# ScalarE scales probability rows ahead of their turn; values of two heads summed into one strip; division and turns behind the value products dropped

### Which function is being tuned?

```python
attn = softmax(q @ k.T * scale); out = attn @ v                  # self, per head
scores = einsum('bhsd,bhnd->bhsn', Q, K) / SCALE                 # cross
topk_scores, topk_indices = top_k(scores, 32)
context = softmax(topk_scores) @ V[topk_indices]
y = t + sum_e(w[e] * (silu(t @ ew1[e] + eb1[e]) @ ew2[e] + eb2[e]))   # w: softmax of the top 2
x = layernorm(x + self(x)); x = layernorm(x + cross(x, ctx)); x = layernorm(x + y)
```

### What was edited?

Weights of the top 32 are now normalised before the turn. The sum of the 32 exponentials comes from a small exp of the 32 found scores with its accumulator; GpSimd inverts it, ScalarE scales the row of exponentials by it, and GpSimd multiplies the row by `left`, in which found places hold -2^96. That factor reaches all weights; the copy behind the value product takes it out by its scale. Places not found keep their score as a factor, smaller by about 2^96. In self attention the exp accumulates its own sum and GpSimd divides the rows. The value product of a head gives 16 rows; two heads share a strip of 32 rows, each with zero columns in the other's place, and both accumulate. So the result lies with features on partitions, and goes straight to the output projection. The core of the diff:

```diff
+            slots = values.rearrange("p (m w) -> p m w", w=HW)
+            heads = src.rearrange("p (m e d) -> p m e d", e=2, d=HD)
+            nc.scalar.activation(slots[:, :, 0:HD], heads[:, :, 0, :], ACT.Copy)
+            return nc.scalar.activation(slots[:, :, QUAD:HW], heads[:, :, 1, :], ACT.Copy)
+
+        def window(h):
+
+            first = HW * (h // 2) + HD * (h % 2)
+            return slice(first, first + QUAD)
+
+        def bank_order(g):
+
+            return sorted(SELF_ORDER[GROUP * g:GROUP * g + GROUP])
...
-            def keep_top(seq, s):
+                nc.gpsimd.tensor_tensor(nmax[p][:, :], top[p][:, :, 0], minus_one[:, :], ALU.mult).then_inc(nmax_ready, 1)
+
+            def invert_sums(seq, s):
 
                 p = (seq.par + s) % 2
-                for j in range(2):
-                    pool.wait_ge(e_left_ready, seq.at(TILES, 2 * s + j + 1))
-                    nc.gpsimd.tensor_tensor(e_all[p][:, j, :], e_all[p][:, j, :], e_left[:, j, :], ALU.subtract)\
-                        .then_inc(p_ready, 1)
+                pool.wait_ge(den_ready, seq.at(TILES, 2 * s + 2))
+                nc.gpsimd.tensor_tensor(rden[p][:, :], den[p][:, :], minus_one[:, :], ALU.pow).then_inc(rden_ready, 1)
+
+            def keep_top(seq, s, j):
+
+                p = (seq.par + s) % 2
+                pool.wait_ge(all_taken, seq.at(TILES, 2 * s + j + 1))
+                pool.wait_ge(scaled, seq.at(TILES, 2 * s + j + 1))
+                nc.gpsimd.tensor_tensor(e_all[p][:, j, :], e_all[p][:, j, :], left[p][:, j, :], ALU.mult)\
+                    .then_inc(p_ready, 1)
+
+            def norm_self(A, g):
+
+                n = min(TILES, GROUP * g + GROUP) - GROUP * g
+                at = slice(GROUP * g, GROUP * g + n)
+                is_drained(pool, f"g{g % 2}", A, f"sc{g}")
+                nc.gpsimd.tensor_tensor(rden_self[:, at], den_self[:, at], minus_one[:, 0:1].to_broadcast([P, n]), ALU.pow)\
+                    .then_inc(rden_self_ready, 1)
+                pool.wait_ge(rden_self_ready, A.at(4, g + 1))
+                nc.gpsimd.tensor_tensor(e_self[:, at, :], e_self[:, at, :],
+                                        rden_self[:, at].unsqueeze(2).to_broadcast([P, n, T]), ALU.mult).then_inc(p_self_ready, 1)
...
+                    last_pair = (C, PAIRS - 1) if s == 0 else (B, s - 1)
+                    if last_pair[0]:
+                        invert_sums(*last_pair)
+                        keep_top(*last_pair, 0)
                     if B:
                         negate_max(B, s)
+                    if last_pair[0]:
+                        keep_top(*last_pair, 1)
...
-                    if s == 2 and D_:
-                        for e in range(SILU_FIRST, NE):
-                            gate_hidden(D_, e)
+                    if s == 2:
+                        if D_:
+                            gate_hidden(D_, SILU_FIRST)
+                            gate_hidden(D_, SILU_FIRST + 1)
+                        if A:
+                            norm_self(A, 0)
+                            norm_self(A, 1)
+                        if D_:
+                            for e in range(SILU_FIRST + 2, NE):
+                                gate_hidden(D_, e)
+                        if A:
+                            norm_self(A, 2)
+                            norm_self(A, 3)
...
-            def exp_left(seq, s):
+            def sum_top(seq, s):
                 p = (seq.par + s) % 2
                 for j in range(2):
-                    act.wait_ge(all_taken, seq.at(TILES, 2 * s + j + 1))
-                    wait(act, p_ready, seq.at(TILES, 2 * s + j - 1))
-                    nc.scalar.activation(e_left[:, j, :], left[p][:, j, :], ACT.Exp, bias=nmax[p][:, j:j + 1])\
-                        .then_inc(e_left_ready, 1)
+                    act.wait_ge(all_found, seq.at(TILES, 2 * s + j + 1))
+                    nc.scalar.activation(e_top[:, j, :], top[p][:, j, :], ACT.Exp, bias=nmax[p][:, j:j + 1],
+                                         accum_out=den[p][:, j:j + 1]).then_inc(den_ready, 1)
+
+            def scale_all(seq, s):
+                p = (seq.par + s) % 2
+                act.wait_ge(rden_ready, seq.at(PAIRS, s + 1))
+                for j in range(2):
+                    act.wait_ge(s_drained[j], seq.at(PAIRS, s + 1))
+                    nc.scalar.activation(e_all[p][:, j, :], e_all[p][:, j, :], ACT.Copy, scale=rden[p][:, j:j + 1]).then_inc(scaled, 1)
...
+                    last = nc.scalar.activation(e_self[:, at, :], banks[which][0][:, T * n:T * n + T],
+                                                ACT.Exp, bias=nmax_self[:, at:at + 1], accum_out=den_self[:, at:at + 1])
...
+                        sum_top(*last_pair)
+                        scale_all(*last_pair)
...
-                            evacuate("z", C, "pv", [(oT[:, :], z_ps[:, 0:HG * T])])
+                            is_filled(act, "z", C, "pv")
+                            nc.scalar.activation(attT[:, :, :], two(z_ps), ACT.Copy, scale=-1.0 / MARK).then_inc(z_drained, 1)
...
-                    dve.wait_ge(dve_step, found[j])
-                    ins = nc.vector.match_replace(left[p][:, j, :], topn[:, j, :], left[p][:, j, :], LOWEST)
+                    if k == ROUNDS - 1:
+                        dve.wait_ge(all_found, B.at(TILES, 2 * s + j + 1))
+                    else:
+                        dve.wait_ge(dve_step, found[j])
+                    ins = nc.vector.match_replace(left[p][:, j, :], best[j], left[p][:, j, :], -MARK)
...
-            def normalize(which, seq, use):
-
-                src, _, _, drained = banks[which]
-                is_filled(dve, which, seq, use)
-                heads = src[0:T, 0:NH * QUAD].rearrange("p (h v) -> p h v", h=NH)
-                link(nc.vector.reciprocal(rden[:, :], heads[:, :, HD]))
-                nc.vector.tensor_tensor(att[:, :].rearrange("p (h d) -> p h d", h=NH), heads[:, :, 0:HD],
-                                        rden[:, :].unsqueeze(2).to_broadcast([T, NH, HD]), ALU.mult).then_inc(drained, 1)
...
+                pe.wait_ge(p_self_ready, A.at(4, g + 1))
+                for n, t in enumerate(bank_order(g)):
+                    last = nc.tensor.transpose(banks[which][0][0:T, P * n:P * n + P], e_self[:, SELF_ORDER.index(t), :], ident[:, :])
...
+            def pv(C, c, odd):
+
+                for n in range(KCH):
+                    for q in range(QUADS):
+                        h = HPC * c + 2 * q + odd
+                        last = nc.tensor.matmul(z_ps[QUAD * q:QUAD * q + QUAD, T * c:T * c + T],
+                                                vx[C.par][:, VW * n:VW * n + VW][:, window(h)], pT[:, n, T * h:T * h + T],
+                                                start=(not odd and n == 0), stop=(odd and n == KCH - 1))
...
-            def heads_back(dst):
-
-                for g in range(HG):
-                    last = nc.tensor.transpose(dst[0:T, P * g:P * g + P], oT[:, T * g:T * g + T], ident[:, :])
...
-                            turn(g2, att).then_inc(g2_filled, 1)
...
-                            self_pv(A)
+                            self_probs(A, 2)
+                            self_probs(A, 3)
...
+                            self_pv(A)
...
-                            turn(g0, att).then_inc(g0_filled, 1)
```

More of the change, by code:

```diff
@@ L23 @@
 ROUNDS = TOPK // 8
-HV = HD + 1
 QUAD = 32
 QUADS = P // QUAD
-HG = NH // QUADS
-SPILL = QUAD - HV
+HEADS2 = NH // 2
+HW = QUAD + HD
+VW = HEADS2 * HW
 PARTS = 3
@@ L35 @@
 LOWEST = -3.0e38
-G0_USES = ["qk", "sc0", "sc2", "pt0", "pt2", "pv", "aoT", "k0", "v01"]
-G1_USES = ["v", "sc1", "sc3", "pt1", "pt3", "ao", "proj", "k1", "x1T", "q", "v2"]
-G2_USES = ["coT", "x2T", "up0", "up2", "up4", "up6"]
+MARK = 2.0 ** 96
+G0_USES = ["qk", "sc0", "sc2", "pt0", "pt2", "pv", "k0", "v01"]
+G1_USES = ["v", "sc1", "sc3", "pt1", "pt3", "proj", "k1", "x1T", "q", "v2"]
+G2_USES = ["x2T", "up0", "up2", "up4", "up6"]
 SELF_ORDER = [0, 7, 1, 8, 2, 9, 5, 12, 4, 11, 3, 10, 6, 13]
 TILE_ORDER = [0, 2, 4, 6, 1, 5, 3, 10, 8, 12, 7, 9, 11, 13]
-Z_USES = ["pv", "co", "wo", "r1", "up1", "up3", "up5", "up7"]
+Z_USES = ["pv", "wo", "r1", "up1", "up3", "up5", "up7"]
 Y_USES = ["logits", "wT", "wbcA", "wbcB", "y"]
@@ L134, in decoder_kernel @@
         q_self, kT_self, q_cross = (sb(n, [P, DC, T]) for n in ("q_self", "kT_self", "q_cross"))
-        v_s = sb("v_s", [T, NH * HV + SPILL])
+        v_s = sb("v_s", [T, VW])
         qd_self = sb("qd_self", [P, DC, SLOTS, T])
@@ L139, in decoder_kernel @@
         pT_self = sb("pT_self", [T, ROWS])
-        rden, att = sb("rden", [T, NH]), sb("att", [T, D])
+        den_self, rden_self = sb("den_self", [P, TILES]), sb("rden_self", [P, TILES])
         attT = sb("attT", [P, DC, T])
@@ L146, in decoder_kernel @@
         kT = [sb(f"kT{p}", [P, DC, NK]) for p in range(2)]
-        vx = [sb(f"vx{p}", [KC, KCH * NH * HV + SPILL]) for p in range(2)]
-        oT = sb("oT", [P, HG * T])
```

(107 more changed lines are left out.)

26 lines of the change are left out of this document (1 added, 25 removed).

### Where does the old version spend its time?

The page is one execution under the profiler, slowest core; times in us unless marked ns, Lnnn a source line. Parts: engine busy times, 40 slices in busy tenths (PEclk is TensorE's granted clock), DMA queues, the critical chain, the costliest instruction groups (busy, mean ns, idle before and its releaser), DMA issues.

```text
span 1148.2 us, 25135 instructions
## 1 busy us (share of the span) xinstructions
PE 1063.4 (93%) x8626; PEld 849.5 (74%) x8626; DVE 1025.3 (89%) x3157; ACT 799.6 (70%) x1983; POOL 515.3 (45%) x774
## 2 busy tenths in 40 slices
PE   7678799999999999999999999999999999989797
PEld 6445587878777777777878787877777787767685
DVE  1799999999999999999999999999999999999310
ACT  3345587786968687786968777686968778685632
POOL 2323245373545445363544536354544536344323
PEclk9768899999999999999999999999999999999899
DMA  3070000000000000000000000000000000000000
GB/s 113 23 302 14 1 23 2 26 2 15 13 13 15 1 27 1 27 2 13 15 6 23 2 27 1 26 2 13 16 1 27 1 27 2 6 2 5 1 5 5
DMA packets 11790, 24.28 MB, mean 21 GB/s; under 512 B 2216, under 2 KB 8336, under 8 KB 11408
## 3 DMA queue, kind: packets, MB, share of 16 engines
q1 hardware_dynamic: 11216, 14.26, 4.3%
q10 hardware_dynamic: 448, 8.41, 1.8%
HBM read 20.83 MB, written 1.84 MB: 20 GB/s over the span
## 4 chain that ended last, share of the span: by engine, by line
DVE 49%; PE 35%; issue 12%; ACT 3%; SPq 1%; DMA 1%; DVEq 0%; POOL 0%; POOLq 0%; ACTq 0%
DVE topn L698 19%; DVE left L706 19%; PE y_ps L898 13%; PE z_ps L819 6%; PE s_ps L819 4%; PE g L819 4%; PE t_ps L884 3%; DVE top L692 3%; DVE left L702 2%; PE g L870 2%; DVE nmax_self L716 1%; PE g L912 1%; PE g L835 1%; DVE gate L759 1%; PE g L930 1%
## 5 line engine op out<-in xcount | busy, mean ns | idle before, releaser
L706 DVE MATCH_REPLACE8 left<-topn,left 128x375 f32<-128x375 f32 x672 | 353.2, 533 | 0.0
L698 DVE MAX8 topn<-left 128x8 f32<-128x375 f32 x672 | 344.4, 540 | 4.1 <-issue 0.2
L358 POOL TENSOR_TENSOR e_all<-e_all,e_left 128x375 f32<-128x375 f32 x224 | 216.5, 988 | 95.4 <-ACT e_left L454 95.3
L898 PE MATMUL y_ps<-ew_s,hid 128*112 128x256 f32 x1024 | 238.6, 382 | 0.0
L898 PEld LDWEIGHTS y_ps<-ew_s,hid 128*112 128x112 f32 x1024 | 175.7, 178 | 39.3 <-issue 5.2
L437 ACT ACTIVATE pT<-t_ps 125x384 f32<-125x384 f32 x224 | 113.3, 506 | 103.9 <-PE t_ps L884 102.1
L884 PEld LDWEIGHTS t_ps<-ident,e_all 128*125 128x125 f32 x672 | 97.9, 194 | 83.4 <-issue 69.4
L884 PE MATMUL t_ps<-ident,e_all 128*125 128x128 f32 x672 | 127.5, 300 | 24.8 <-ACT pT L437 17.4
L377 POOL TENSOR_TENSOR hid<-hid,gate_bc 128x448 f32<-128x448 f32 x128 | 141.4, 1137 | 12.1 <-ACT gate_bc L437 12.0
L351 POOL TENSOR_TENSOR nmax<-top,minus_one 128x2 f32<-128x2 f32 x112 | 21.6, 192 | 266.6 <-DVE top L692 264.8
L462 ACT ACTIVATE e_all<-s_ps,nmax 128x375 f32<-128x375 f32 x224 | 117.4, 586 | 25.9 <-DVE left L702 25.9
(11 more groups left out here) (138 smaller groups left out, 1485.9 us busy)
## 6 DMA issues: line engine op xcount, KB each, us to landing
ew_s<-in_ew ACTq DMA_DIRECT2D x2, 4096.0 KB
ctxT_s<-in_ctxT SPq DMA_DIRECT2D x16, 375.0 KB, 3.0
x0T<-in_xT SPq DMA_DIRECT2D x16, 112.0 KB, 2.2
x<-in_x SPq DMA_DIRECT2D x16, 112.0 KB, 2.0
out_x<-xo SPq DMA_DIRECT2D x16, 112.0 KB, 1.9
wqkv_s<-in_wqkv SPq DMA_DIRECT2D x1, 512.0 KB, 4.3
wqkv_s<-in_wqkv SPq DMA_DIRECT2D x1, 256.0 KB, 4.4
wk_s<-in_wk SPq DMA_DIRECT2D x1, 256.0 KB, 5.4
```

What stands on the lines that cost most here:

```text
L358: nc.gpsimd.tensor_tensor(e_all[p][:, j, :], e_all[p][:, j, :], e_left[:, j, :], ALU.subtract)\
L698: found[j] = step(nc.vector.max(topn[:, j, :], left[p][:, j, :]))
L706: ins = nc.vector.match_replace(left[p][:, j, :], topn[:, j, :], left[p][:, j, :], LOWEST)
L898: last = nc.tensor.matmul(y_ps[0:T, 0:D], hid[:, e, c, :], ew2_s[:, e, c, :], start=False, stop=(e == NE - 1 and c == HC - 1))
```

### How fast was the old version?

| what | value |
|---|---|
| median of three runs | 1150.96 us |
| profiled execution, its own time | 1149.91 us |
| its span in the trace | 1148.2 us |
| TensorE busy, matmul | 1063.4 us (93%) |
| VectorE busy | 1025.3 us (89%) |
| ScalarE busy | 799.6 us (70%) |
| GpSimd busy | 515.3 us (45%) |
| chain that ended last, shares | VectorE 49%, TensorE 35%, issue 12%, ScalarE 3% |
| mean granted TensorE clock | 0.966 of full speed |

### What did the forecast say?

VectorE was taken to bound the steady state. From 1151 us, 23 us of VectorE work and 3 us of tail gave 1125; with some coming back as waits, 1127 us was predicted, range 1114 to 1146.

### Did it help?

Change in run time: +24.8%.

The change made the kernel slower: 1437.18 us (1435.35 to 1439.04, four runs) against 1150.42 us beside it, a ratio of 1.248 (95% interval 1.245 to 1.252). That is 287 us, or 18 us for each of 16 sequences.

The account below looks back on a forecast made before the run.

Parts of the forecast that it names:

- What bounds the kernel: Steady state, 200 to 900 us: VectorE bounds it, its searches waiting almost nothing, 4.5 us; a pair takes 9.3 us.
- The gain, 23 us of VectorE's time: Self and cross attention: 14.8 us saved in the 700 us window, 22.6 us over 32 pairs, all on the path.
- The four instructions a sequence: VectorE's reciprocal and scaled copy behind the value products, for self and for cross attention: 14.1 us busy in the window.
- The 3 us allowed for a shorter tail: After the last search: TensorE loses twelve turns a sequence, which shortens the tail as well, 3 us.
- Both engines have room on average: ScalarE and GpSimd take the added work: small exponentials, 5.5 us in 65.3 us, and four GpSimd multiplications a sequence.
- They cost the same; the scaling can start before the last replacement: Exponential of the rest becomes a scaling, subtraction a multiplication, each of the same width, so no added cost.
- The strongest way to a slower kernel: Pair 2: TensorE stands behind GpSimd's overfull queue, giving 1125 + 40 = 1165 us; slower by any way had chance 0.13.
- 4 us of self rows: GpSimd's queue in pair 2: the new self multiplications take about 4 us.
- 2.5 us lost a sequence: Pair 2: what VectorE loses if TensorE stands behind GpSimd's work, 40 us in the whole kernel.
- GpSimd's 10.5 us in a pair of 9.3: Pair 2's queue: 2 x 0.99 us top scores, 4 x 1.14 us gating, about 4 us self multiplications.
- ScalarE's added sums: ScalarE, each sequence: fourteen new small exponentials near 0.39 us each, 5.5 us in 65.3 us, for which it has room.

### Why was the prediction wrong?

**What bounds the kernel.** The prediction said that VectorE bounds it, since in 700 us its searches waited only 4.5 us. That reading held for the kernel before. It failed as a statement on the change: VectorE waited so little because what feeds it arrived in time, and the change made the feeding longer. Afterwards VectorE idles 55.9 us of the same 700 us for scores and 57.5 us for a layer norm's input from GpSimd, and 114 first searches fit where 150 did. The Trainium skill, Perfetto Trace Analysis, Identifying the Most-Contended Engine, takes the engine with the highest occupancy as the one to optimise first, and judges TensorE by its FLOPs or its weight loads and not by its matmul row. By that it was VectorE here, at 89% busy against 74% for the weight loads; less work for it gave a slower kernel, and its share did not show how little slack the loop through the other engines had.

**The gain, 23 us of VectorE's time.** The four instructions a sequence are gone; in the kernel before they took 21.6 us of VectorE (6.8 + 6.8 + 4.0 + 4.0 us), nearly as summed. But the gain never showed in the time: what VectorE no longer computes it waits. Even with the new waits mostly taken out (the exp of new scores and the negated maximum put first in their turns, the division of the self attention rows left out) the kernel took 1191 us, not 1125, though VectorE was busy 24 us less than before (1001.0 against 1025.3 us). The 3 us allowed for a shorter tail did not come either: from the last search to the end are 75.8 us before and 79.0 us after.

**"Both engines have room on average": the step that failed.** The prediction added up ScalarE's and GpSimd's new work, found room, and let it cost next to nothing: 1127 us, where 1437 us were measured. It did not ask what waits behind the new work. In the changed order, the exp that frees the score banks (the two PSUM tiles into which TensorE writes the next scores) stands behind the whole round trip of the pair before: small exponentials on ScalarE, a power on GpSimd (0.70 us), the scaling on ScalarE, one multiplication on GpSimd (0.98 us), and then the negated maximum. In an ordinary pair it came 3.4 us after the first small exponential, with two waits of 0.8 us in between. With the exp and the maximum put first, and all work of the change kept, the kernel took 1306 us instead of 1437 us: the order alone is worth 131 us. The Trainium skill, PSUM — Partial Sum Buffer, Engine vs sequencer instructions, says that the queues of ScalarE, VectorE and GpSimd are strictly first in, first out. The trace of that reordered kernel agrees: in one pair 2 VectorE had the maxima at 650.2 us, and GpSimd's 0.19 us negation started at 659.6 us, behind the self rows (the new division of self attention's exponentials by their sums).

**"They cost the same; the scaling can start before the last replacement."** The widths are the same, and so are the durations, nearly: 981 ns against 988 ns for the multiplication, 600 against 620 for the scaling. But the exp of what was left, in the kernel before, waited for nothing of GpSimd's current turn, and the scaling needs GpSimd's power; ScalarE stood 186.5 us ahead of it.

**The strongest way to a slower kernel.** The prediction named the right place, pair 2 in GpSimd's queue, and mis-sized it: 4 us of self rows, 2.5 us lost a sequence, a kernel of 1165 us. The 2.5 us had no working; GpSimd's 10.5 us in a pair of 9.3 would give 1.2. Measured, the self rows are 7.1 us a sequence (59.5 + 53.7 us over 16), since its four powers take 0.93 us each in the mean and had no price in the sum. A power did stand in the trace of before, 0.55 us on 112x1 in the layer norms. The prediction let TensorE stand behind these rows, and TensorE did idle 6.5 us there, as ScalarE stood 7.9 us for pair 2's power. VectorE was held on a second way that the prediction did not name: GpSimd computes a power for another sequence's layer norm behind pair 2's work, and VectorE, in the middle of its search, stops for it, 7.2 us in the sequence shown and 97.4 us in all (1.9 us before). By the times of that sequence the two ways are about as long: the scores behind TensorE's idle time came another 0.7 us later. Without the self rows, the kernel took 1337 us; on top of the better order, leaving them out is worth 115 us (1306 to 1191 us).

**The main cause, then:** the new work on GpSimd was put into the chain that leads from one pair to the next, in two places. In each of seven pairs the score banks' release waits for a ScalarE–GpSimd round trip; with the order changed and all work kept the kernel is 131 us faster, VectorE's wait for scores falls from 111.1 to 60.3 us over the kernel, and its wait for the scores of self attention from 58.8 to 13.9 us. In pair 2 that release, and the power of another sequence's layer norm for which VectorE stops its search, stand behind 7.1 us of self rows as well: with these left out of the change, VectorE's wait for the layer norm's power falls from 97.4 to 2.9 us and the kernel is 100 us faster. The better order and leaving the self rows out together give back 246 of 287 us. Whether the self rows would cost as much elsewhere in GpSimd's queue was not tried, nor the layer norm's power ahead of them; by the times above that alone would leave VectorE waiting for the scores.

**ScalarE's added sums** cost little once the exp of the scores and the negated maximum are first and the self rows left out: 12.5 us of the time, although ScalarE's busy time is 83 us less without them (792.6 us against 875.3 us). In the change's own order they stand at the head of each round trip, about 0.7 of its 3.4 us; what they cost there was not measured.

**The clock followed.** The mean granted clock fell from 0.966 to 0.871, and came back to 0.947 with the exp and the maximum first and the self rows left out, with no edit to TensorE's instructions but one wait. After its 6.5 us of idle time in pair 2, TensorE ran at a granted 0.60 in the next 6 us, most of it therefore at 1.2 GHz and not at 2.4. Here are two stretches of the kernel after the change, by engine: window, its length, busy time of TensorE matmul and weight load, VectorE, ScalarE, GpSimd, then the clock.

```profile
615.00:630.00 15.00, 12.74 (x62) 8.51 (x60) 12.22 (x37) 12.10 (x33) 7.17 (x8) 0.77 0.01 3
...
648.00:654.00 6.00, 5.77 (x51) 4.10 (x52) 4.27 (x13) 2.66 (x7) 0.95 (x3) 0.60 0.00 0
```

In the first of them sixteen matmuls of the experts' second layer take 5.44 us; the kernel before did the same sixteen in 3.71 us. Over the whole kernel the same 8434 matmuls keep TensorE busy 1168.0 us in the change and 1067.5 us with the better order and no self rows. So part of the 246 us is probably clock, lost in the wake of the waits; how much of these 100 us lay on the path was not measured.

**What stays open.** With the better order and no self rows the kernel is still 37 us above the one before beside it (1191.0 against 1153.6 us), and 12.5 of them are the sums. For the rest VectorE still waits longer than before, 59.7 against 14.4 us for scores and 22.5 against 1.9 us for the layer norm's power over the whole kernel; which link of the chain is longer there has not been isolated.

### What carries over to other kernels?

When work moves from a full engine to one with room, look for what stands behind it in that engine's queue, also work of other sequences, and add up the chain from one stage to the next, hop by hop, before adding up shares. A small instruction that others wait for (here a 0.19 us negation) belongs ahead of long ones in its queue. A sum that goes from ScalarE to GpSimd and back holds ScalarE up for the work there, here 0.8 us a pair, unless ScalarE has something else to do in between.

### What did the runs show of the hardware?

A power on GpSimd costs 0.70 us on 128x2 and 0.93 us in the mean on 128x4 and 128x2, where a multiplication of 128x2 takes 0.19 us; on 128x4 alone it was 1.0 us in the timeline, as long as a multiplication of 128x375 (0.98 us). A sum taken with ScalarE's accumulator is a second record of about 0.2 us that overlaps its neighbours: the self exponentials, each with its read, followed each other at 0.33 us, and six of them took 2.03 us where six without a sum took 1.58 us in the kernel before.
